# Spreading the 20 small loads of V_ip's diagonal over other steps of the first batch (cross attention, 16 batches, one core)

## The chip, the core and the metric

The kernel runs on one NeuronCore of a Trainium2 chip. The metric is the device time of one execution in microseconds (us). Three executions before the change took 755.47, 754.86 and 751.55 us, median 754.86. The profiled execution is the one of 755.47 us; its span between the first and the last instruction is 753.7 us.

## The reference

For each of 16 batches: x is 112 rows of 320 channels, the context is 375 rows of 512 channels, of which the last 4 are image-prompt (IP) rows. There are 20 heads of 16 channels.

```
q = heads(x @ W_q);  k = heads(text @ W_k);  v = heads(text @ W_v)
probs = softmax(q k^T / 4);  text_out = probs v
qsem = l2norm(probs @ text);  sem = qsem @ l2norm(ip)^T
fused = q (ip W_k_ip)^T / 4 + 0.5 sem
probs_ip = softmax(fused) * mask;  ip_out = probs_ip @ (ip W_v_ip)
out = (text_out + ip_out) @ W_out + b_out + x
```

The values V_ip = ip W_v_ip, 4 rows of 320 channels for each batch, are the only part of this that the change concerns.

## The kernel before

**Tiling.** A batch is worked off in 18 steps (NB = 18, `t` from 0). Step t handles one tile of 128 score rows (the first 14 tiles: head t's 112 rows and 16 rows that belong to heads 18 and 19) or 112 rows (the last 4). In a step TensorE (PE) multiplies the scores of the tile three steps ahead (`scores`, L717), transposes the probabilities one step ahead (`transposes`, L725), multiplies the step's products with the Gram matrix and with V (`products`, L742 to L752), and makes a piece of the next batch's Q, K, V or Gram matrix (`make`, L640 to L696). VectorE (DVE), ScalarE (ACT) and GpSimd (POOL) take minima, exponentials, high and low halves, and norms. Each engine runs its own list in a fixed order, and semaphores order the engines among each other. [...]

**The stacks of Q and K.** A score tile is one matmul of `q_st` with `k_st`, in which the high and low halves of 16 channels stand under each other in 128 partitions. There are two `k_st`, for even and odd batches; the second one lies in the memory of the raw weights and so appears as `w_raw` in the profile. They are filled by DMAs. For the next batch SyncE's queue (SP) issues, in the current batch: at step 2 (Q_OUT_STEP) two stores of Q to DRAM (`q_bounce`, L286) and eight loads of the rows for heads 18 and 19 (`q_st<-q_hi/q_lo`, L300); at step 3 (Q_IN_STEP) four loads of `q_st` from DRAM (L295); at step 4 (K_EXTRA_STEP) eight loads into `k_st` (L311); at step 7 (K_OUT_STEP) two stores of K to DRAM (`k_bounce`, L290); at step 8 (K_IN_STEP) four loads of `k_st` from DRAM (L306), behind a wait for the stores. At step 12 x is loaded (L345), at 14 and 15 the 16 extra rows of the first 14 tiles go through DRAM to where they belong (L403 to L410), and at step 0 the context and x of the batch after the next are loaded (L333 to L340).

SP executes its list in order. A wait in it holds up everything behind it, and each DMA issue takes time on it. Steps are only places in its list: SP is not tied to the step in which PE is, other than by its waits. PE in turn waits for the next batch's stacks in `scores` of the next batch's tile 0, which is in its list at step 15 of the current batch:

```
if t == (0 if b.n else XP):
    pe.wait_ge(s_kst[b.odd], stacked_k(b))
    pe.wait_ge(s_qst[b.odd], stacked_q(b))
```

**V_ip.** V_ip of all batches is computed once, in the setup (`vip_rows`, L1263). In batch 0 at step 0 SP stores it to DRAM (`bring_v_ip`, L415). Later in batch 0, `spread_v_ip(h0, h1)` waits for this store to have landed and for the memset of the target, and then loads for each head h its 4 rows into the diagonal block of `vip_diag` (80 x 16 x 320), one DMA a head, 4 KB each, in runs of 16 floats. The dictionary VIP_AT says at which steps, and how many heads at each:

```
if b.n == 0 and t in VIP_AT:
    done = sum(VIP_AT[at] for at in VIP_AT if at < t)
    spread_v_ip(done, done + VIP_AT[t])
```

This stands in SP's list ahead of what the other constants put into the same step. The first reader of `vip_diag` is `finish(f, 1)` (L779), which for batch 0 is in PE's list at step 13 of batch 1.

Of the kernel before, what the change touches and what calls it, by code (L numbers as in the profile page):

```python
# [82 lines left out]
TEXT_OUT_STEP = 4  # L83
K_IP_STEP, RESIDUAL_STEP = 1, 11
Q_OUT_STEP, Q_IN_STEP, K_EXTRA_STEP, K_OUT_STEP, K_IN_STEP, LOAD_X_STEP, MOVE_OUT_STEP, MOVE_IN_STEP = 2, 3, 4, 7, 8, 12, 14, 15
VIP_AT = {9: 5, 10: 5, 11: 5, 13: 5}
S_PAD = P
T_PAD = NT * P
K_PITCH = T_PAD
# [41 lines left out]
def build(nc, x, x_t, ctx_t, ip, ip_t, mask, w_q, w_k, w_v, w_k_ip, w_v_ip, w_out, b_out, out):  # L131
# [6 lines left out]
    with stack:  # L138
# [188 lines left out]
        def _(sp):  # L327
# [84 lines left out]
            def bring_v_ip():  # L412

                sp.wait_ge(s_setup_ev, 4)
                sp.dma_start(scratch[:, :], vip_rows[:, :]).then_inc(s_vip_out, 16)  # L415

            def spread_v_ip(h0, h1):

                sp.wait_ge(s_vip_out, 16)
                sp.wait_ge(s_pool_set, 2)  # L420
                vip_view = scratch.rearrange("(n b) c -> n b c", n=NIP)
                for h in range(h0, h1):
                    sp.dma_start(vip_diag[h * NIP:(h + 1) * NIP, :, h * DH:(h + 1) * DH],
                                 vip_view[:, :, h * DH:(h + 1) * DH]).then_inc(s_vip_in, 16)
# [28 lines left out]
            def body(b, prepare, turning, finishing):  # L453
                for t in range(NB):
# [3 lines left out]
                    if b.n == 0 and t == 0:  # L458
                        bring_v_ip()
# [3 lines that stand above are left out]
                    if prepare and t == Q_OUT_STEP:  # L463
# [867 lines left out]
```

## Time and profile before

| | |
|---|---|
| time of the profiled execution, its span | 755.47 us, 753.7 us |
| median of three executions | 754.86 us (751.55 to 755.47) |
| busy share of the span: PE, PE's weight loads | 96%, 75% |
| DVE, ACT, POOL | 86%, 74%, 57% |
| granted TensorE clock, mean | 0.995 of full |
| DMA, mean | 90 GB/s |
| chain of work that ended last: PE, DVE, issue | 64%, 15%, 7% |

A line of the timeline has the start of an instruction or of a merged run, its duration, the engine, the line of the kernel, the operation, what it writes and reads, and the count; in brackets the idle time ahead of it and what ended that. "SPq" is the DMA issuing of SyncE. A line of the windows has, for each engine, the busy time and in brackets the number of instructions, then the granted clock, the DMA engines' mean busy share and GB/s.

### The profile page before, as it was taken

To read this page: it belongs to the slowest core of one execution; us is meant where nothing else is said; L and a number is where in the kernel's file an instruction comes from. 1 tells how busy PE (TensorE), PEld (TensorE's weight loads), DVE (VectorE), ACT (ScalarE), POOL (GpSimd) and SP (SyncE) were. 2 spreads that over 40 slices of the span, in tenths; PEclk is the share of its full clock that TensorE was granted. 3 is DMA by queue.
4 is the path that set the end of the run, shared out by engine and by line. 5 is a ranking of instruction groups with operands and counts; after the bars stand their busy time and mean duration, and the time that the engine had idled before them with its cause. 6 is when DMAs were issued, how large, how long until landed. Compare 5 with 4: busy or idle time off the path is not lost.

```text
span 753.7 us, 22634 instructions
## 1 busy us (share of the span) xinstructions
PE 724.7 (96%) x7279; PEld 564.7 (75%) x7279; DVE 647.0 (86%) x1860; ACT 556.2 (74%) x1590; POOL 428.7 (57%) x515
## 2 busy tenths in 40 slices
PE   7799999999999999999999999999999999999887
PEld 5477778787877878778787777878777787877664
DVE  4478998989889898988989898899989889898983
ACT  5368687777868778687877878777787878777770
POOL 7245646456564655646565565556656565654653
PEclk9999999999999999999999999999999999999999
DMA  9655362541636345252534436253352624234000
GB/s 262 134 142 109 75 137 63 85 119 37 123 71 122 79 69 131 41 121 72 117 85 59 97 81 126 72 113 82 62 104 72 132 72 85 61 59 103 11 5 17
DMA packets 136195, 67.95 MB, mean 90 GB/s; under 512 B 76320, under 2 KB 136016, under 8 KB 136080
## 3 DMA queue, kind: packets, MB, share of 16 engines
q1 hardware_dynamic: 131504, 63.77, 40.0%
q10 hardware_dynamic: 4576, 2.74, 1.3%
q8 instruction: 61, 1.00, 0.6%
q14 instruction: 54, 0.44, 0.2%
HBM read 39.76 MB, written 15.24 MB: 73 GB/s over the span
## 4 chain that ended last, share of the span: by engine, by line
PE 64%; DVE 15%; issue 7%; POOL 4%; SPq 3%; ACT 3%; DMA 2%; POOLq 0%; DVEq 0%; ACTq 0%
PE ps_gram L742 13%; PE ps_prep L640 12%; PE ps_pT L725 10%; PE ps_gram L743 9%; PE ps_prep L696 5%; PE ps_score L717 4%; PE ps_val L751 3%; DVE pT_lo L1112 3%; DVE low L1107 2%; POOL dual L570 2%; DVE quad_junk L1125 2%; PE ps_prep L790 2%; PE ps_val L752 2%; POOL nrm L577 2%; DVE k_lo L1047 1%
## 5 line engine op out<-in xcount | busy, mean ns | idle before, releaser
L570 POOL TENSOR_TENSOR dual<-prob 128x371 f32<-128x371 f32 (+1 forms) x288 | 253.9, 882 | 295.9 <-ACT prob L940 295.8
L742 PE MATMUL ps_gram<-gram_hi,pT_hi 125*128 125x371 f16 (+1 forms) x864 | 272.3, 320 | 0.1
L743 PE MATMUL ps_gram<-gram_lo,pT_hi 125*128 125x371 f16 (+2 forms) x864 | 230.1, 267 | 0.0
L934 ACT ACTIVATE pT_hi<-ps_pT 125x384 f16<-125x384 f32 (+1 forms) x288 | 139.2, 483 | 108.4 <-PE ps_pT L725 101.6
L924 ACT ACTIVATE prob<-ps_score,low 128x371 f32<-128x371 f32 (+1 forms) x288 | 165.6, 575 | 41.4 <-DVE low L1107 37.5
L1112 DVE TENSOR_TENSOR pT_lo<-ps_pT,pT_hi 125x384 f16<-125x384 f32 (+1 forms) x288 | 155.4, 540 | 33.2 <-ACT pT_hi L934 29.0
L1107 DVE TENSOR_REDUCE low<-ps_score 128x1 f32<-128x371 f32 (+1 forms) x288 | 155.0, 539 | 20.9 <-PE ps_score L717 15.9
L725 PE MATMUL ps_pT<-ident,prob 128*125 128x128 f32 (+1 forms) x864 | 144.0, 275 | 14.3 <-DVE pT_lo L1112 7.6
L1125 DVE CUSTOM_DVE_ANT_0 quad_junk<-ps_gram,dual 128x371 f32<-128x371 f32 (+1 forms) x288 | 153.0, 531 | 3.1 <-issue 0.6
L725 PEld LDWEIGHTS ps_pT<-ident,prob 128*125 128x125 f32 (+1 forms) x864 | 128.8, 187 | 34.3 <-ACT prob L924 15.0
L751 PE MATMUL ps_val<-val,pT_hi 125*128 125x84 f16 (+3 forms) x864 | 152.3, 196 | 0.0
L940 ACT ACTIVATE prob<-prob 128x371 f16<-128x371 f32 (+1 forms) x288 | 151.7, 527 | 0.0
L752 PE MATMUL ps_val<-val,pT_lo 125*128 125x42 f16 (+3 forms) x864 | 141.2, 181 | 0.0
L751 PEld LDWEIGHTS ps_val<-val,pT_hi 125*128 125x128 f16 (+1 forms) x864 | 80.2, 96 | 45.3
L742 PEld LDWEIGHTS ps_gram<-gram_hi,pT_hi 125*128 125x128 f16 (+1 forms) x864 | 84.3, 98 | 9.6 <-DVE gram_lo L1050 0.3
L743 PEld LDWEIGHTS ps_gram<-gram_lo,pT_hi 125*128 125x128 f16 (+1 forms) x864 | 83.9, 97 | 9.7 <-issue 2.6
L752 PEld LDWEIGHTS ps_val<-val,pT_lo 125*128 125x128 f16 (+1 forms) x864 | 79.1, 97 | 15.5
L577 POOL TENSOR_TENSOR nrm<-nrm,minus_half 112x7 f32<-112x7 f32 (+1 forms) x48 | 74.0, 1542 | 2.4 <-DVE nrm L1138 0.6
L640 PE MATMUL ps_prep<-w_hi,text_lo 128*128 128x320 f16 x184 | 54.9, 298 | 0.0
L640 PE MATMUL ps_prep<-w_lo,text_hi 128*128 128x320 f16 x184 | 54.8, 298 | 0.0
L640 PE MATMUL ps_prep<-w_hi,text_hi 128*128 128x320 f16 x184 | 54.7, 297 | 0.0
L928 ACT ACTIVATE meta<-ps_score 128x4 f32<-128x4 f32 (+1 forms) x288 | 51.7, 180 | 0.0
(200 smaller groups left out, 1481.2 us busy)
## 6 DMA issues: line engine op xcount, KB each, us to landing
ctx_sb<-in_ctx_t SPq DMA_DIRECT2D x15, 750.0 KB, 4.9
w_raw<-k_bounce SPq DMA_DIRECT2D x32, 216.0 KB, 3.9
k_st<-k_bounce SPq DMA_DIRECT2D x28, 216.0 KB, 3.9
k_bounce<-k_hi SPq DMA_DIRECT2D x15, 288.0 KB, 4.3
k_bounce<-k_lo SPq DMA_DIRECT2D x15, 288.0 KB, 4.2
q_st<-q_bounce SPq DMA_DIRECT2D x60, 63.0 KB, 2.5
k_st<-k_hi SPq DMA_DIRECT2D x32, 84.0 KB, 3.2
k_st<-k_lo SPq DMA_DIRECT2D x32, 84.0 KB, 3.6
```

The source lines that it names most:

```text
L570: nc.gpsimd.tensor_tensor(dual[0:r, t % 2, :], prob[0:r, g % 4, 0:TX], prob_16[0:r, t % 2, :], ALU.subtract).then_inc(s_dual, 1)
L640: last = nc.tensor.matmul(dst, parts_l(a, c), parts_r(b_, c), start=(n == 0), stop=(n == total - 1))
L725: last = nc.tensor.transpose(ps_pT[0:TC, i * r:(i + 1) * r], prob[0:r, g % 4, i * TC:(i + 1) * TC], ident[0:r, 0:r])
L742: nc.tensor.matmul(ps_gram[t % 2][:, 0:TX], hi, gh[0:TROWS[i], i, :], start=(i == 0), stop=False, skip_group_check=True)
L743: last = nc.tensor.matmul(ps_gram[t % 2][:, i * TC:TX], hi, gl[0:TROWS[i], i, i * TC:TX], start=False, stop=(i == NT - 1), skip_group_chec ...
L751: nc.tensor.matmul(out_, pT_hi[0:r, t % 2, i, :], v[0:r, i, heads, :], start=(i == 0), stop=False, skip_group_check=True)
L752: last = nc.tensor.matmul(out_[:, :, 0:VW], pT_lo[0:r, t % 2, i, :], v[0:r, i, heads, 0:VW], start=False, stop=(i == NT - 1), skip_group_c ...
L924: nc.scalar.activation(prob[0:r, g % 4, 0:TX], ps_score[t % 2][0:r, 0:TX], ACT.Exp, bias=low[0:r, g % 4:g % 4 + 1], scale=-1.0).then_inc(s ...
L940: nc.scalar.activation(prob_16[0:r, t % 2, :], prob[0:r, g % 4, 0:TX], ACT.Copy, scale=0.5).then_inc(s_prob_16, 1)
L1107: nc.vector.tensor_reduce(low[0:r, g % 4:g % 4 + 1], ps_score[t % 2][0:r, 0:TX], AX.X, ALU.min).then_inc(s_low, 1)
L1112: nc.vector.tensor_tensor(pT_lo[:, t % 2, :, 0:r], ps_pT[0:TC, 0:NT * r].rearrange("p (c s) -> p c s", s=r), pT_hi[:, t % 2, :, 0:r], ALU. ...
L1125: nc.vector.tensor_tensor_reduce(out=quad_junk[0:r, :], in0=ps_gram[t % 2][0:r, 0:TX], in1=dual[0:r, t % 2, :], scale=1.0, scalar=0.0, op0 ...
```

## The change

Only the distribution of the 20 head loads over the steps of batch 0 differs. The DMAs, their sources and targets, and everything else in the kernel are the same.

```
-VIP_AT = {9: 5, 10: 5, 11: 5, 13: 5}
+VIP_AT = {1: 4, 2: 4, 3: 4, 4: 3, 5: 3, 10: 1, 11: 1}
```

18 of the 20 loads now stand at steps 1 to 5, ahead of the stores and loads of the next batch's Q and K, and two at steps 10 and 11.

## Rows read from the trace of the kernel before

**Rows 1.** The page: span, busy time and share of PE and DVE.
```profile
span 753.7 us, 22634 instructions
PE 724.7 (96%) x7279; PEld 564.7 (75%) x7279; DVE 647.0 (86%) x1860; ACT 556.2 (74%) x1590; POOL 428.7 (57%) x515
```
**Rows 2.** Windows of a steady batch: busy time by engine, clock, DMA share, GB/s.
```profile
105.00:150.00 45.00, 44.20 (x454) 34.77 (x453) 40.05 (x116) 34.55 (x102) 25.95 (x30) 1.00 0.44 93
```
**Rows 3.** Timeline of SP, batch 0 from step 0 to the end of step 7.
```profile
42.92 0.60 SPq L415 DMA_DIRECT2D v_ip_scratch<-vip_rows  x1
43.56 0.59 SPq L286 DMA_DIRECT2D q_bounce<-q_hi  x1
...
50.24 2.56 SPq L295 DMA_DIRECT2D q_st<-q_bounce  x4
53.39 1.21 SPq L311 DMA_DIRECT2D w_raw<-k_hi  x2
...
59.52 0.64 SPq L290 DMA_DIRECT2D k_bounce<-k_hi  x1
60.20 0.97 SPq L290 DMA_DIRECT2D k_bounce<-k_lo  x1
```
**Rows 4.** Timeline of SP, batch 0 from step 8, and into batch 1.
```profile
63.94 2.51 SPq L306 DMA_DIRECT2D w_raw<-k_bounce  x4
66.54 9.94 SPq L423 DMA_DIRECT2D vip_diag<-v_ip_scratch  x15
76.53 0.45 SPq L345 DMA_DIRECT2D x_sb<-in_x  x1
77.08 3.19 SPq L423 DMA_DIRECT2D vip_diag<-v_ip_scratch  x5
80.39 0.54 SPq L403 DMA_DIRECT2D raw_bounce<-raw  x1
...
83.06 0.30 SPq L409 DMA_DIRECT2D raw<-raw_bounce  x1
...
84.97 0.54 SPq L340 DMA_DIRECT2D xt_sb<-in_x_t  x1
87.17 0.36 SPq L286 DMA_DIRECT2D q_bounce<-q_hi  x1
```
**Rows 5.** Waits of SP from 36 to 110 us: total, times, longest.
```profile
SPq L306 <- DMA k_bounce<-k_hi: 4.4, 2, 2.7
SPq L409 <- DMA meta_bounce<-meta: 1.6, 1, 1.6
SPq L351 <- ACT q_hi L899: 1.6, 1, 1.6
SPq L300 <- POOL w_raw L564: 0.6, 1, 0.6
```
**Rows 6.** The moved loads: issue duration in ns (min/median/max), first and last start.
```profile
L423 SPq DMA_DIRECT2D vip_diag<-v_ip_scratch x20: 592/603/751, 66.5 to 79.7; - x20
```
**Rows 7.** V_ip's store to DRAM (L415), issue to landing.
```profile
DMA to landing us min/median/max: 4.7/4.7/4.7
```
**Rows 8.** K's stores to DRAM (L290, 55 to 66 us), issue to landing.
```profile
DMA to landing us min/median/max: 4.4/4.4/4.5
```
**Rows 9.** K's four loads (L306, 60 to 67 us): issues, and issue to landing.
```profile
L306 SPq DMA_DIRECT2D w_raw<-k_bounce x4: 544/611/615, 63.9 to 65.8; - x4
DMA to landing us min/median/max: 3.1/4.2/4.7
```
**Rows 10.** PE's score instructions that read batch 1's K stack, 30 to 110 us.
```profile
L717 PEld LDWEIGHTS ps_score<-w_raw,q_st x15: 95/98/98, 75.6 to 109.7; 128*128 128x128 f16 x15
L717 PE MATMUL ps_score<-w_raw,q_st x15: 319/322/323, 75.8 to 109.8; 128*128 128x375 f16 x15
```
**Rows 11.** Windows around the end of batch 0 (columns as rows 2).
```profile
71.00:76.50 5.50, 5.50 (x54) 4.39 (x52) 4.88 (x16) 4.31 (x15) 4.64 (x6) 1.00 0.06 6
75.00:90.00 15.00, 14.33 (x169) 11.37 (x166) 13.33 (x41) 10.61 (x33) 10.22 (x13) 1.00 0.39 93
```
**Rows 12.** Timeline of PE: the setup's longest gap, and the same operation ahead of it.
```profile
23.11 0.30 PE L640 MATMUL ps_gram<-w_lo,text_hi 128*128 128x320 f16 x1
23.25 0.30 PE L640 MATMUL ps_gram<-w_hi,text_lo 128*128 128x320 f16 x1
...
26.95 0.45 PE L640 MATMUL ps_gram<-w_hi,text_hi 128*128 128x320 f16 x1 [2.99 <-DVE k_lo L1047]
27.19 0.47 PE L640 MATMUL ps_gram<-w_lo,text_hi 128*128 128x320 f16 x1
27.46 0.47 PE L640 MATMUL ps_gram<-w_hi,text_lo 128*128 128x320 f16 x1
```
**Rows 13.** Windows of PE alone: busy, granted clock, DMA share, GB/s.
```profile
25.00:27.00 2.00, 0.05 (x1) 0.90 0.67 122
27.00:29.00 2.00, 2.00 (x8) 0.50 0.80 185
29.00:31.00 2.00, 1.24 (x5) 0.75 0.86 153
31.00:33.00 2.00, 1.60 (x12) 1.00 0.61 66
```
**Rows 14.** Timeline of PE: a gap in batch 1 step 0, behind the stacks' wait.
```profile
82.61 0.56 PE L725 MATMUL ps_pT<-ident,prob 128*125 128x128 f32 x3 [0.59 <-ACT prob L924]
```

## The prediction

> **What bounds the kernel now.** I read the page first: PE is busy for 724.7 of 753.7 us, DVE for 86% [rows 1]. A steady batch lasts some 44 us, and in a 45 us window PE is busy for 44.20 us at full granted clock [rows 2]. So there is less than 1 us of slack in a batch, and time in which PE stands still is not won back later. Then I read the timeline of SP's queue in batch 0, as the change touches nothing else. The reader is to see there that SP is not idle but saturated: from 42.92 us, where V_ip is stored, to 61.17 us it issues with only one real break, 0.6 us ahead of 53.39 (for a POOL memset), then waits 2.7 us until K's store has landed, and issues K's four loads from 63.94 to 66.45 [rows 3 to 5]. Those loads are the last thing that batch 1's first score tile needs. The 20 loads of V_ip came only behind them, from 66.54 on, where nobody urgently wanted SP [rows 4]. Last I read when PE uses the result: its first weight load from batch 1's K stack starts at 75.6 us [rows 10]. The last of K's four loads was issued at 65.8 and needed 4.7 us at most, so it had landed by 70.5 [rows 9]. The slack of this transfer is 75.6 - 70.5 = 5.1 us.
>
> **What the change moves.** Nothing is added or removed: the same 20 issues. 18 of them go from behind K's loads to ahead of K's stores, in a queue that is executed in order. Three terms delay K's loads.
>
> First, the issues themselves. One run of 15 takes 9.94 us, 0.663 us each with the gap between two; the instruction alone is 592 to 751 ns, median 603 [rows 4, 6]. 18 x 0.663 = 11.9 us. The bounds are 18 x 0.592 = 10.7 and 18 x 0.751 = 13.5 us.
>
> Second, a wait that was free before. The first V_ip load must wait for the V_ip store to land. The store is issued at 42.92 and lands 4.7 us later, at 47.62 [rows 3, 7]. Before, SP came to this wait at 66.5. Now it comes at step 1, at 43.52, where the store's issue ends: 47.62 - 43.52 = 4.1 us of standing still, and behind the wait in SP's list are both stores of Q and everything of K. The store itself is issued in the same place, behind the same context load, so I take its measured landing. If it landed as fast as the fastest of K's loads, 3.1 us [rows 9], the wait would be 2.5 us; the top is 4.1.
>
> A rule of the Trainium skill bears on this ("DMA: Bandwidth & Descriptors", section "Latency and other measured facts"): the fixed cost of a DMA is some 2 us, mostly the receipt from the target memory, and grows with HBM load. By that figure the wait would be 2 - 0.6 = 1.4 us and the result below 2.7 us lower; the row of this very store, taken under load, has 4.7, and I go by it.
>
> Third, a saving: the 0.6 us wait for POOL's memset [rows 5] is over long before SP gets there. Other waits of this stretch don't shrink: K's loads wait for K's stores, and these are issued directly ahead of them in both orders (4.4 us from issue to landing [rows 8]).
>
> Sum for K's loads: 4.1 + 11.9 - 0.6 = 15.4 us later. K's first store is issued at 59.5 + 15.4 = 74.9, the first of K's loads at 79.3, the last one lands at 70.5 + 15.4 = 85.9 us. PE wants it at 75.6. **PE stands still for 85.9 - 75.6 = 10.3 us** (15.4 minus the slack of 5.1). Bounds: (2.5 + 10.7 - 0.6 - 1.1 for a last landing of 3.6 instead of 4.7) - 5.1 = 6.4; (4.1 + 13.5) - 5.1 = 12.5.
>
> Q's stack is late as well, but earlier than K's: its four loads would be issued at 50.24 + 4.1 + 12 x 0.663 = 62.3 to 64.9 us, well ahead of 75.6.
>
> Behind the waiting score tile in PE's list are the transposes of tile 16, the products of tile 15 and the pieces of batch 1's preparation, so all of PE stops, and within a step DVE, ACT and POOL stop too, as their lists are in step order. None of them can work ahead, so on release the pipeline has the state that it had, only later.
>
> The moved loads' traffic: in 71 to 76.5 us SP issued eight of them and almost nothing else flew, and the DMA engines were busy for 0.06 of that time [rows 11], 0.33 us for eight. 18 of them are below 1 us of the engines, spread over 25 us in which SP paces them: nothing. The Trainium skill ("DMA: Bandwidth & Descriptors", "Specifications") warns that pieces below 512 B don't reach line rate, and these runs are 64 B; its 4 KB example occupies 0.68 us, 12.2 us for 18. The row shows far less, and by either price it fits between two issues.
>
> **TensorE's clock.** In the setup PE stood still for 2.99 us, and its next matmuls started 0.267 us apart instead of 0.135 [rows 12]. The granted clock was 0.90, 0.50 and 0.75 in three 2 us windows and 1.00 after [rows 13], that is 1.2 GHz for 0.2 / 0.5 x 1 + 2 + 1 = 3.4 us, a loss of 0.1 x 2 + 0.5 x 2 + 0.25 x 2 = 1.7 us. A stall of 10.3 us will bring the clock down too, and PE is then nearly the only bound. I take 1.7 us; bounds 0.9 (half of it falls on other engines' time) and 3.4 (twice, as the clock here is down before work resumes).
>
> **What absorbs.** PE idles for 15.00 - 14.33 = 0.67 us in 75 to 90 us, 0.59 of it waiting for ACT in batch 1 step 0 [rows 11, 14]. With PE on the slower clock these gaps close: minus 0.6, bounds 0 and 0.7.
>
> **What is freed.** SP no longer issues 13.8 us of V_ip loads in 66.5 to 80.3 us. In the new order it issues two of them and x's load behind K's (81.8 + 1.3 + 0.5 = 83.6 us), then moves the extra rows: 83.6 instead of 80.39 [rows 4], while PE and all who wait for that are 10.3 us late, so nobody sees it. The context load ends at 85.5 before, at some 89 now; the next thing SP waits for is batch 2's Q from ACT, for which it waited 1.6 us already [rows 5] and which comes at 87.17 + 10.3 or later. SP is then in step again, and batches 1 to 15 run as before. `vip_diag` is first read around 114 us: no gain from having it early.
>
> **Sum.** 10.3 + 1.7 - 0.6 = 11.4 us. On the profiled execution's own 755.47 us (span 753.7 plus 1.8 around it): 766.9 us. The median of the runs before is 0.6 us lower, so for the median I expect 754.86 + 11.4 = **766.3 us**, 1.5% slower.
>
> **Rivals.**
> 1. *The stall is there, but at its lower bounds.* V_ip's store lands sooner, issues cost 0.59 us, K's last load lands sooner since nothing is queued behind it. Stall 6.4, clock 0.9, absorbed 0.7: +6.6, 761.5 us. For it: landings spread from 3.1 to 4.7 us [rows 9]. Against: the 18 issues alone are priced by 20 of the same kind.
> 2. *The stall costs more than its length.* The clock stays at 1.2 GHz for twice the 3.4 us, or backpressure on SP as in L290's 0.97 us [rows 3]: 12.5 + 3.4 = +15.9, 770.8 us. For it: nothing is known of the clock after a gap this long in mid-kernel. Against: setup recovered in 3.4 us.
> 3. *Not slower: the freed stretch counts and the early issues are hidden.* Between 66.5 and 80.3 us SP was late for the extra rows and the context of batch 2, and these could be what held batch 1's first steps. Price: at most the 0.67 us that PE idles in 75 to 90, 754.2 us. It decides if K's loads are delayed by less than the slack of 5.1 us. With the wait of 4.1 minus 0.6 already in, 18 issues would have to take under 1.6 us, 0.09 us each, against 0.59 at the least in the rows. So only if SP doesn't execute its list as I read it.
> 4. *The stall is there but is made up.* If batches 1 to 15 had slack, part would return. Rows 2 leave 0.8 us a batch, and those gaps are ends of chains between engines that move with PE. It would give some 757 us.
>
> **How the numbers follow.** My forecast (763.5 to 769 us) has 0.68, rival 1 0.14, rival 2 0.10, rival 3 0.03, rival 4 0.05. The range goes from 760.5, just past rival 1's time, to 770.5 us. What can be told from no change is 0.5%, 3.8 us: up to 758.6 us is the same. Faster 0.02, same 0.04 (rivals 3 and 4), slower 0.94.
>
> **What would show it.** In the new profile: SP with a gap of about 4 us behind the V_ip store, ended by its landing; 18 V_ip issues of 0.66 us between 47.6 and 75 us; K's four loads at about 79.3 us; the first score matmul that reads w_raw at about 86 with an idle time of some 10 us ahead of it, released by the DMA k_bounce; granted clock 0.5 for some 3 us there, and nothing different in the length of batches 1 to 15. I am wrong if SP doesn't stop at the V_ip store, if the first matmul from w_raw still starts near 76 us, or if PE's gap is there but the end is not later by about as much.

## The result and the profile after

The changed kernel took 766.16 us in the median of four executions (765.32 to 766.71), the kernel before 754.38 us beside it (751.55 to 755.47). The ratio is 1.0162 with a 95% interval of 1.0132 to 1.0192: 11.8 us slower, between 10.0 and 14.5 us. The forecast was 766.3 us. The same kernel timed once more gave 765.33 against 754.09 us, ratio 1.0139 (1.0108 to 1.0170).

The profiled execution of the changed kernel took 762.73 us (span 760.9), less than any of the timed ones. So I don't compare spans but distances within a trace.

Timeline of SP after the change, batch 0 from step 0 on (start, duration, queue, line, operation, count), which answers to [rows 3, 4]:

```profile
41.34 0.59 SPq L415 DMA_DIRECT2D v_ip_scratch<-vip_rows  x1
46.13 5.40 SPq L423 DMA_DIRECT2D vip_diag<-v_ip_scratch  x8
51.58 0.45 SPq L286 DMA_DIRECT2D q_bounce<-q_hi  x1
...
58.43 2.64 SPq L423 DMA_DIRECT2D vip_diag<-v_ip_scratch  x4
61.11 2.54 SPq L295 DMA_DIRECT2D q_st<-q_bounce  x4
63.75 1.98 SPq L423 DMA_DIRECT2D vip_diag<-v_ip_scratch  x3
...
71.69 2.48 SPq L423 DMA_DIRECT2D vip_diag<-v_ip_scratch  x3
74.21 0.45 SPq L290 DMA_DIRECT2D k_bounce<-k_hi  x1
74.71 0.49 SPq L290 DMA_DIRECT2D k_bounce<-k_lo  x1
76.66 2.54 SPq L306 DMA_DIRECT2D w_raw<-k_bounce  x4
79.32 1.41 SPq L423 DMA_DIRECT2D vip_diag<-v_ip_scratch  x2
```

The reader is to see the hole behind the first line (41.93 to 46.13), then the 18 loads between the stores and loads of Q and K. SP's waits in 36 to 110 us, and then PE's (total, times, longest), say who ended them:

```profile
SPq L351 <- ACT q_hi L899: 9.4, 1, 9.4
SPq L423 <- DMA v_ip_scratch<-vip_rows: 4.1, 1, 4.1
...
SPq L306 <- DMA k_bounce<-k_hi: 1.4, 1, 1.4
...
PE ps_score L717 <- DMA w_raw<-k_bounce: 8.9, 1, 8.9
```

The 4.1 us at the V_ip store is new; the POOL wait of [rows 5] is gone; and PE has one new wait, of 8.9 us, for K's loads, ahead of the first score of batch 1 (at 83.13 us). SP's 9.4 us for Q of batch 2 shows that SP is early again afterwards. Windows of PE over this stretch (busy, instructions, granted clock, DMA share, GB/s):

```profile
75.00:77.00 2.00, 0.00 (x0) 0.99 0.89 288
77.00:79.00 2.00, 0.00 (x0) 0.50 0.46 134
...
83.00:85.00 2.00, 1.87 (x9) 0.50 0.04 2
85.00:87.00 2.00, 2.00 (x13) 0.50 0.53 68
87.00:89.00 2.00, 2.00 (x24) 0.95 1.02 360
89.00:91.00 2.00, 2.00 (x35) 1.00 0.22 60
```

The clock fell to 1.2 GHz within the gap and came back about 4 us after PE resumed at 83.13 us. Later batches are as before: PE is busy for 44.20 of 45 us in 120 to 165 us in both traces, as in [rows 2].

```profile
120.00:165.00 45.00, 44.20 (x458) 34.83 (x456) 40.28 (x117) 34.51 (x101) 25.89 (x31) 1.00 0.45 93
```

From the first matmul that reads `vip_diag`, in batch 1, to the last one, in the last batch, it takes 630.9 us before (114.7 to 745.6) and 630.8 us after (123.5 to 754.3). So nothing of the loss is won back in between.

A measure that leaves out the setup and the end, which differ between executions, is the distance from the first score that reads `w_raw` to the first matmul that reads `vip_diag`: 114.7 - 75.8 = 38.9 us before, 123.5 - 83.1 = 40.4 us after. The gap cost 8.9 us and what came behind it 1.5 us, together 10.4 us. The spans differ by only 7.2 us since in the profiled execution after the change the setup reached PE's wait 1.6 us earlier (83.13 - 8.92 = 74.2 against 75.8), and the end behind the last V_ip matmul took 6.6 instead of 8.1 us.

### The profile page after: what moved, and what is told of

It reads as the page before. It is cut to its first block, busy times and chain, and to the rows that moved or that the text cites. A ratio compares the mean times of both kernels' runs of the same rounds, so it can differ in the third digit from the quotient of the medians.

```text
span 760.9 us, 22637 instructions
## 1 busy us (share of the span) xinstructions
PE 725.9 (95%) x7279; PEld 565.0 (74%) x7279; DVE 645.9 (85%) x1860; ACT 554.9 (73%) x1590; POOL 428.0 (56%) x515
## 4 chain that ended last, share of the span: by engine, by line
PE 62%; DVE 14%; issue 8%; SPq 6%; POOL 4%; DMA 3%; ACT 3%; POOLq 0%; DVEq 0%; ACTq 0%
PE ps_gram L742 12%; PE ps_prep L640 12%; PE ps_pT L725 9%; PE ps_gram L743 8%; PE ps_prep L696 5%; PE ps_score L717 4%; PE ps_val L751 3%; DVE pT_lo L1112 2%; DVE low L1107 2%; POOL dual L570 2%; DVE quad_junk L1125 2%; PE ps_prep L790 2%; PE ps_val L752 2%; SPq L423 2%; POOL nrm L577 1%
## 5 line engine op out<-in xcount | busy, mean ns | idle before, releaser
L717 PE MATMUL ps_score<-w_raw,q_st 128*128 128x375 f16 x144 | 46.5, 323 | 8.9 <-DMA w_raw<-k_bounce 8.9
```

## The experiments

Theory: SP's list is executed in order, and K's loads come late by the sum of the wait and of the issues ahead of them; what goes beyond 5.1 us stops PE, and a long stop costs slow clock besides. In each expectation "w_raw score" is the first score of batch 1.

### The 18 loads without the wait

```
VIP_AT = {3: 12, 4: 3, 5: 3, 10: 1, 11: 1}
```

> The same 18 loads ahead of K's stores, but the first 12 at step 3, behind Q's stores and extra rows, so that V_ip's store has landed when SP comes to the wait for it. Theory (the delay of K's loads is the sum of the wait of 4.1 us and 18 issues of 0.66 to 0.69 us): K's loads come about 4 us earlier than in the changed kernel, PE's gap ahead of the first w_raw score is about 8.9 - 4 = 5 us, the clock still falls; time about 4 us below the changed kernel, 762 us. Rival (the issues alone set the stall, SP's wait at the store is covered by something else): no different from the changed kernel, 766 us.

760.71 against 754.04 us, ratio 1.0086 (1.0057 to 1.0115): 6.7 us over the kernel before and 5 below the changed one. V_ip's first load followed SP's own work at 48.72 us without a stop, and PE's gap was

```profile
PE ps_score L717 <- DMA w_raw<-k_bounce: 4.7, 1, 4.7
```

and the distance from this score to the V_ip matmul 119.9 - 79.2 = 40.7 us, 1.8 more than before, so 4.7 + 1.8 = 6.5 us. The wait counts for its length, and the issues for theirs.

### The wait without the loads

```
+ if b.n == 0 and t == 1:
+     sp.wait_ge(s_vip_out, 16)
  VIP_AT = {9: 5, 10: 5, 11: 5, 13: 5}
```

> The kernel before, with only the wait for V_ip's store added at step 1 of batch 0; all 20 loads stay at steps 9 to 13. Theory: SP stands still for about 4 us, K's loads come some 3.5 us later (0.6 us of another wait goes), which is below the slack of 5.1 us, so no gap at PE and no change of the time (754 to 755 us). Rival (a wait at the head of the queue costs its length, 4 us): 758 us and a gap ahead of the first w_raw score.

This expectation failed, and my theory with it in part: 760.50 against 754.04 us, ratio 1.0077 (1.0050 to 1.0104), about 6 us slower. But the rival's gap wasn't there either: the first w_raw score started at 75.7 us as before. The time was lost behind it: from this score to the V_ip matmul it took 120.0 - 75.7 = 44.3 us, 5.4 more than before. Waits of this kernel in 74 to 110 us:

```profile
DVE rsum L1135 <- POOL vals L576: 4.1, 1, 4.1
...
POOL vals L576 <- DMA meta<-meta_bounce: 3.7, 1, 3.7
PE ps_pT L727 <- DVE pT_lo L1114: 2.7, 1, 2.7
```

and its SP timeline, to be held against [rows 4]:

```profile
67.64 2.81 SPq L306 DMA_DIRECT2D w_raw<-k_bounce  x4
70.55 9.94 SPq L423 DMA_DIRECT2D vip_diag<-v_ip_scratch  x15
...
87.09 0.30 SPq L409 DMA_DIRECT2D raw<-raw_bounce  x1
```

Read from bottom to top of the waits: PE waits for DVE, DVE for POOL's sum of values at step 0 of batch 1 (two lines further down in this kernel), POOL for the extra rows, whose way back SP issued at 87.09 instead of 83.06 us. There is a **second deadline** behind K's. In the kernel before, DVE's wait at this place was 0.4 us, as long as POOL's sum itself takes, and POOL had no wait ahead of that sum (first DVE's wait, then POOL's timeline):

```profile
DVE rsum L1133 <- POOL vals L574: 0.4, 1, 0.4
...
85.60 0.85 POOL L570 TENSOR_TENSOR dual<-prob 128x371 f32<-128x371 f32 x1
86.39 0.42 POOL L574 TENSOR_TENSOR vals<-raw 112x126 f32<-112x126 f32 x1
```

The slack of this deadline can be read like K's. The last of the rows' loads (L410) was issued at 83.40 us and landed 1.9 us later, at 85.3, and POOL took up its sum at 86.39: 1.1 us. With the wait alone it was issued at 87.44 us and took 2.5 us, so it landed 4.6 us later than before, and 4.6 - 1.1 = 3.5 us is close to POOL's wait of 3.7.

In the run of the wait alone the granted clock was then 0.50 in the windows 92 to 94 and 94 to 96 us, behind a PE gap of 2.75 us.

### The same wait, with the loads elsewhere

```
-VIP_AT = {9: 5, 10: 5, 11: 5, 13: 5}
+VIP_AT = {8: 4, 9: 5, 10: 5, 13: 4, 15: 2}
...
+ if b.n == 0 and t == 1:
+     sp.wait_ge(s_vip_out, 16)
```

> The same added wait at step 1 as in the run of the wait alone, which cost 6 us, and the 20 loads at steps 8 (4, where SP waits for K's stores), 9 (5), 10 (5), 13 (4) and 15 (2, where SP waits for the extra rows' stores). Theory (there is a second deadline: the extra rows must be back before POOL's sum of values at step 0 of batch 1; SP reached it with under 1 us to spare, and the added wait pushed it over): SP comes to the extra rows some 4 us earlier than with the wait alone, so DVE's wait of 4.1 us for the sum of values, PE's gap of 2.7 us and the slow clock are gone; time within 1 us of the kernel before, 754 to 755 us. Rival (the added wait costs through Q's stack or through K's): still 760 us.

754.12 against 754.65 us, ratio 0.9992 (0.9974 to 1.0011): the 6 us are gone although the wait is still there. SP issues six of the 20 loads where it would have waited anyway, and the rows return at their old time; DVE's wait is again the 0.4 us of the kernel before:

```profile
64.02 2.80 SPq L423 DMA_DIRECT2D vip_diag<-v_ip_scratch  x4
66.89 3.21 SPq L306 DMA_DIRECT2D w_raw<-k_bounce  x4
...
80.46 0.44 SPq L404 DMA_DIRECT2D meta_bounce<-meta  x1
81.00 1.26 SPq L423 DMA_DIRECT2D vip_diag<-v_ip_scratch  x2
82.52 0.31 SPq L409 DMA_DIRECT2D raw<-raw_bounce  x1
```

K's loads come at 66.89 us here and at 67.64 us with the wait alone, both without a gap at the w_raw score. So it was the second deadline, and neither Q's nor K's stack, that cost the 6 us.

### The same places without the wait, and no loads at all

First the places alone:

```
-VIP_AT = {9: 5, 10: 5, 11: 5, 13: 5}
+VIP_AT = {8: 4, 9: 5, 10: 5, 13: 4, 15: 2}
```

> The kernel before with VIP_AT = {8: 4, 9: 5, 10: 5, 13: 4, 15: 2}: six of the 20 loads stand where SP would wait anyway. Theory: K's loads are not late, the extra rows come some 3 to 4 us earlier; where an execution of the kernel before misses the second deadline this gains, in the one profiled it did not miss it: 753 to 754 us, same or faster by up to 1 us. Rival (K's loads are pushed beyond their slack by the four loads ahead of them): 756 us or more.

755.11 against 754.65 us, ratio 1.0003 (0.9987 to 1.0019): no change. Then no loads at all; PE waits for V_ip's store in place of the loads:

```
-                    if b.n == 0 and t in VIP_AT:
-                        done = sum(VIP_AT[at] for at in VIP_AT if at < t)
-                        spread_v_ip(done, done + VIP_AT[t])
...
-                    pe.wait_ge(s_vip_in, 16 * H)
+                    pe.wait_ge(s_vip_out, 16)
```

> The kernel before without the 20 V_ip loads at all (vip_diag stays zero, so the image-prompt part of the output is missing), to see what they cost where they stood. Theory: they held nothing that ended last, so no gain beyond 1 us: 753.5 to 754.4 us. Rival (SP's 13 us of issues at steps 9 to 13 hold the start of batch 1): 2 us or more faster.

755.26 against 754.65 us, ratio 1.0000 (0.9984 to 1.0015). This kernel leaves out the image-prompt part of the output. In the kernel before the 20 loads cost nothing where they stood, within 0.16%. So no placing of them can gain more than that, and none of these versions beats the kernel before.

### The loads at step 8

```
VIP_AT = {8: 18, 10: 1, 11: 1}
```

> The 18 loads between K's stores and K's loads (step 8) in place of steps 1 to 5. Theory: the wait for K's stores to land (2.7 us in the profile of before) covers 4 of the 18 issues and the wait for V_ip's store is long over, so K's loads come 18 x 0.67 - 2.7 = 9.4 us later than in the kernel before; 9.4 - 5.1 = 4.3 us of gap at PE, and the clock falls: 754.4 + 4.3 + 1.7 - 0.6 = 760 us. Rival (only what stands ahead of K's stores hurts): no change from before.

759.81 against 754.04 us, ratio 1.0073 (1.0053 to 1.0093), as expected in size. K's loads were issued at 73.36 instead of 63.94 us, 9.4 us later: the wait for K's stores covered some of the issues. But in the profiled execution PE had no gap at the first w_raw score, which it only reached at 79.6 us. It had been held up at the start of batch 0, by a load that none of these edits touches, the context of batch 2 (first ACT's waits in 40 to 60 us, then PE's timeline):

```profile
ACT text_hi L879 <- DMA ctx_sb<-in_ctx_t: 4.6, 1, 4.6
...
49.43 0.47 PE L717 MATMUL ps_score<-k_st,q_st 128*128 128x375 f16 x1 [2.35 <-ACT meta L928]
```

followed by a clock of 0.50 in 50 to 54 us. In the kernel before this wait of ACT was 2.00 us. I took the gap of 2.35 us for K's at first, and wrote so in the expectation for twelve loads; the bracket stands on `ps_score<-k_st`, not on `w_raw`, and the clock did not stay at 1.00 behind it. The same kernel once more:

> The 18 loads at step 8 once more. The trace of the first run shows no gap at the first w_raw score, since in that execution the context load held ACT for 4.6 us at the start of batch 0 and brought PE there 3.8 us late. Theory: where the context load holds ACT for 2 us or less, PE reaches the w_raw score at 74.5 to 76 us and waits there for K's loads for 3 to 4.5 us; time about 760 us again. Rival (the 5 us of the first run come from the context load and not from K's): no gap at the w_raw score in this trace either, and a distance of about 38.9 us from it to the V_ip matmul.

758.76 against 754.49 us, ratio 1.0051 (1.0031 to 1.0072), and now the gap is where it belongs:

```profile
PE ps_score L717 <- DMA w_raw<-k_bounce: 3.2, 1, 3.2
```

From that score to the V_ip matmul it took 123.1 - 81.8 = 41.3 us, 2.4 more than before, with the clock at 0.50 in between; 3.2 + 2.4 = 5.6 us. PE came late here too (81.8 - 3.2 = 78.6 us), but so did SP: V_ip's store stands at 45.60 us instead of 42.92, so both were some 2.7 us behind the kernel before, and the gap is little touched by it. So the loads between K's stores and K's loads hurt as those ahead of both, less the wait that they fill.

### Half and two thirds of the loads

```
VIP_AT = {3: 3, 4: 3, 5: 3, 9: 4, 10: 4, 11: 3}     # nine ahead of K
VIP_AT = {3: 4, 4: 4, 5: 4, 9: 4, 10: 4}            # twelve ahead of K
```

> Half the dose: nine of the 20 loads at steps 3 to 5, where the V_ip store has landed, eleven at steps 9 to 11. Theory (K's loads have a slack of 5.1 us; what comes below it is free): K's loads come 9 x 0.68 - 0.6 = 5.5 us later, PE's gap ahead of the first w_raw score is 0 to 0.5 us, the clock stays up, and the extra rows come when they came before, as the count of loads ahead of them is the same: time as before, 754 to 755 us. Rival (each load ahead of K's costs its 0.66 us in proportion): 9/18 of the gain of the 18-load run without the wait, 757 to 758 us.

755.57 against 754.65 us, ratio 1.0012 (0.9996 to 1.0029), no gap at PE: nine are free, as the slack says, or nearly so; the rival's 3 us are excluded.

> Twelve of the 20 loads at steps 3 to 5 (no wait at the store), eight at steps 9 and 10. Theory: K's loads 12 x 0.68 - 0.6 = 7.6 us later, minus the slack of 5.1: a gap of 2.5 us ahead of the first w_raw score; the extra rows as before. A gap of 2.4 us left the clock at 1.00 in the run with the loads at step 8: time 754.6 + 2.5 - 0.6 = 756.5 us; 758 if the clock falls. Rival (proportional to the loads): 12/18 of 6.7 us, 759 us.

755.16 against 754.09 us, ratio 1.0013 (0.9995 to 1.0030), less than expected. The gap was

```profile
PE ps_score L717 <- DMA w_raw<-k_bounce: 0.5, 1, 0.5
```

What I had missed is in the landing times of K's stores. In this kernel, and in the changed one alike, they took

```profile
DMA to landing us min/median/max: 2.4/2.6/2.8
```

where [rows 8] have 4.4 us. The eight big loads of K's extra rows are issued 2.5 to 3.1 us before K's stores here, with V_ip's small ones between, and not directly ahead of them. But this spacing alone doesn't explain it: with nine loads ahead of K it was as wide (2.5 us of V_ip loads), and the stores took as long as before:

```profile
DMA to landing us min/median/max: 4.5/4.5/4.6
```

Why they landed sooner in some kernels stays open. Two of the 8.5 us that twelve issues took came back so.

### The slow clock

```
+ if b.n == 1 and t == 0:
+     pe.wait_ge(s_prob, g - 1); pe.wait_ge(s_ip_score, g - 1)
+     for _ in range(KEEP_WARM):        # 46, then 48
+         nc.tensor.matmul(ps_score[0][:, 0:T], q_st[0][:, 0, :], k_st[0][:, 0, 0:T], start=True, stop=True)
  if t == (0 if b.n else XP):
      pe.wait_ge(s_kst[b.odd], stacked_k(b))
```

> The changed kernel, with 46 matmuls of no use (7.3 us at full clock) in PE's list ahead of the wait for batch 1's stacks. They fill most of PE's gap. Theory (the stall costs its length and besides 2 us of half clock after it): the granted clock stays 1.00 through the gap, the first w_raw score comes at the same time as in the changed kernel, and the time is 1.5 to 2 us below it, 764 us. Rival (the slow clock after the gap is covered by the other engines): same time as the changed kernel, 766 us, or above it if the filler delays the first score.

766.35 us, ratio 1.0178 (1.0138 to 1.0217): no gain to be seen. In its trace the fillers left a wait of 1.9 us, the clock stayed at 1.00 throughout, and from the first w_raw score to the V_ip matmul it took 123.6 - 84.7 = 38.9 us, as in the kernel before. This one trace puts the 1.5 us of the changed kernel down to the slow clock, but in the whole time they drown in the spread: here V_ip's store took 5.4 us to land and SP's issue of K's second store 2.05 us instead of 0.49.

The changed kernel again, and the fillers beside it:

> The changed kernel once more, as the measure for the next run, on the same chip. 765 to 767 us, with a gap of 8 to 10 us ahead of the first w_raw score and 1.5 us of slow-clock loss behind it.

> The changed kernel with 48 filler matmuls (7.7 us) ahead of the wait for batch 1's stacks, beside the changed kernel in the same series, since the first such run was too uncertain for a difference of 1.5 us. Theory (slow clock after the gap costs 1.5 us): first w_raw score to first V_ip matmul 38.9 us as in the kernel before (40.4 in the changed one), and 1 to 2 us below the changed kernel. Rival (the slow clock is made up elsewhere): equal to the changed kernel within 0.5 us.

765.33 us (1.0139, 1.0108 to 1.0170) and 765.77 us (1.0135, 1.0103 to 1.0166): the same. The pair of traces agrees to 0.1 us, first w_raw score at 85.5 and V_ip matmul at 125.6 in both, 40.1 us. The fillers failed to keep the clock up this time:

```profile
83.00:85.00 2.00, 0.42 (x3) 1.00 0.98 197
85.00:87.00 2.00, 1.51 (x9) 0.70 0.23 29
87.00:89.00 2.00, 2.00 (x14) 0.50 0.27 27
89.00:91.00 2.00, 2.00 (x23) 0.94 0.87 251
```

The gap that they left was 2.1 us here and 1.9 us in the first run, with opposite outcomes for the clock. So this pair doesn't tell what a kept clock would gain. The price of slow clock, 1.2 to 1.5 us, rests on distances in traces (38.9 us with the clock up, in the kernel before and the first filler run; 40.4 and 40.1 us with it down, in the two of the changed kernel), not on a timed difference. It isn't fixed either: behind the shorter gaps of 4.7 us (18 loads without the wait) and 3.2 us (step 8, second run), where the clock was at 0.50 as well, the distance grew by 1.8 and 2.4 us.

## Why the prediction came out, and where it didn't

The mechanism was the forecast one. That the time came within 0.2 us of the forecast is luck in part: one term was 2.0 us too large and two were 0.6 and 0.4 us too small, and as the kernel before was 0.5 us faster beside it than in its first three executions, the difference was 11.8 us for the 11.4 us forecast.

*The wait for V_ip's store*, 4.1 us: measured 4.1, and 5.1 us in the second trace of the changed kernel, where the store took 5.8 us to land. The run without it was 5 us faster. The Trainium skill's "DMA: Bandwidth & Descriptors" ("Latency and other measured facts") puts a DMA's fixed cost at some 2 us; the traces have 3.9 to 6.3 us for this store, issued shortly behind a 750 KB load (2.5 us in the kernel before), so its own row was the better guide.

*The issues*, 11.9 us: 5.40 + 2.64 + 1.98 + 2.48 = 12.5 us, 0.69 us each.

*Other waits don't shrink*: this step failed. The prediction took 4.4 us for K's stores in both orders. K's stores landed in 2.4 us instead of 4.4, which gave 2.0 us back. K's loads came 76.66 - 41.34 = 35.3 us behind V_ip's store against 63.94 - 42.92 = 21.0 us before: 14.3 us later instead of 15.4.

*The slack* of 5.1 us: held. Nine loads fit in, twelve gave 0.5 us of gap, eighteen 4.7 us, and eighteen with the wait 8.9 and 9.8 us, for the 10.3 us forecast.

*Clock and what it absorbs*, 1.7 - 0.6 = 1.1 us: measured net 1.5 and 1.2 us. Gross, the slow clock behind the gap was 4 us at half speed, 2.0 us in the first trace, of which 0.5 were made up.

*Sum*: 8.9 + 1.5 = 10.4 and 9.8 + 1.2 = 11.0 us for the 11.4 us forecast; the medians say 11.8 and 11.2 us.

*The moved loads' traffic*, nothing: K's four loads landed in 3.4 to 4.5 us, against 3.1 to 4.7 in [rows 9]. Two slips of the prediction changed nothing: the higher of its two prices for this traffic, 0.68 us a load, is a little more than the 0.663 us between two issues, and the 3.6 us of the lower bound stands in no row (with the 3.1 us of [rows 9] that bound would be 5.9 us).

*What is freed*: right for the change. The extra rows' last load landed at 84.52 + 1.8 = 86.3 us, and as PE and all behind it were 9 us late, POOL wanted it only at 95.42 us. And leaving V_ip's loads out altogether gains nothing. But my sentence that behind K's loads "nobody urgently wanted SP" was wrong. SP had a second customer with 1.1 us to spare, whom the waits of before show only as 0.4 us of DVE for POOL. It took a run that I had expected to show nothing to find it.

Rival 1 (the stall at its lower bounds) is refuted by the gaps of 8.9 and 9.8 us, rival 2 by a clock that was back after 4 us, rival 3 by the first score at 83 us, rival 4 by the unchanged 630.8 us between the first and the last V_ip matmul.

## What to carry to other kernels

A DMA issue of 4 KB took 0.6 to 0.7 us of its in-order queue here, and moving it ahead of an urgent transfer delays that by the issue, plus by any wait that the moved one brings along. Before moving work in a saturated queue, list every consumer behind the new place with its slack, not only the next one: here K's stack had 5.1 us and the extra rows 1.1 us. The places for cheap issues are where the queue waits anyway.

## What the runs showed that I had not expected

A store's time to landing wasn't a constant of the store: K's stores took 4.1 us or more in all seven traces in which they were issued directly behind the eight loads of 84 KB. With 2 us or more of small loads between they took 2.4 to 2.9 us in five traces, but 3.7 to 4.0 us in the first filler run and 4.5 us with nine loads ahead of K. For PE's clock, a gap of 1.9 us left it at 1.00 while 2.1 us in the same place, in another execution of nearly the same kernel, and 2.35 and 2.75 us elsewhere brought 0.50 behind them. And part of the spread between executions may have its place at the start of batch 0: there the context load held ACT not at all in some traces, for 1.3 to 2.7 us in others and for 4.6 us in one, and in that one PE was 3.8 us later at the end of the batch. That the one caused the other was not tried.
